# Router logits of a mixture-of-experts block computed from raw x and mixed by the condition blocks

**Profile.** How to read it: one execution, slowest core, us unless ns; L and a number is a source line. 1 busy time by engine, 2 the same in 40 slices (tenths; PEclk the granted TensorE clock), 3 DMA queues, 4 the chain that set the end, 5 groups by cost and what they waited for, 6 DMA issues and landing times.

```text
span 295.7 us, 4454 instructions
## 1 busy us (share of the span) xinstructions
PE 288.3 (97%) x1264; PEld 232.2 (79%) x1264; DVE 187.7 (63%) x263; ACT 115.7 (39%) x215; POOL 109.4 (37%) x73
## 2 busy tenths in 40 slices
PE   7699999999999999999999999999999999999995
PEld 7678878788888888888888888888888888888864
DVE  2878588866666556665665566665765566566453
ACT  2468445233433443334424432334334433434230
POOL 2000496442444334433443344333443344334420
PEclk9999999999999999999999999999999999999999
DMA  3631489544432334444332434444342434432003
GB/s 98 213 89 57 160 285 213 126 124 124 119 107 85 97 106 107 124 124 124 108 106 75 111 98 123 124 124 124 94 114 68 115 106 124 124 89 89 0 0 142
DMA packets 17600, 33.55 MB, mean 113 GB/s; under 512 B 2650, under 2 KB 8282, under 8 KB 17596
## 3 DMA queue, kind: packets, MB, share of 16 engines
q1 hardware_dynamic: 17548, 33.37, 39.9%
q0 software_dynamic: 48, 0.13, 0.2%
HBM read 32.18 MB, written 1.31 MB: 113 GB/s over the span
## 4 chain that ended last, share of the span: by engine, by line
PE 96%; DMA 2%; DVE 1%; issue 0%; DVEq 0%; POOLq 0%
PE acc L622 11%; PE gate_ps L623 10%; PE gate_ps L622 10%; PE gate_ps L624 10%; PE acc L623 10%; PE acc L624 10%; PE up_ps L622 10%; PE up_ps L623 10%; PE up_ps L624 10%; PE acc L633 1%; DMA gathered<-in_cond_w,table_row 1%; DVE turned L444 1%; PE acc L707 1%; DMA itok_sb<-in_itok 1%; PE acc L706 1%
## 5 line engine op out<-in xcount | busy, mean ns | idle before, releaser
L293 POOL TENSOR_TENSOR inter<-inter,route_bc 128x512 f32<-128x512 f32 x64 | 104.8, 1639 | 172.4 <-DVE inter L484 141.0
L484 DVE TENSOR_TENSOR inter<-silu_sb,up_ps 128x512 f32<-128x512 f32 x64 | 44.0, 688 | 78.7 <-PE up_ps L624 75.4
L334 ACT ACTIVATE silu_sb<-gate_ps 128x512 f32<-128x512 f32 x64 | 38.1, 597 | 104.3 <-PE gate_ps L624 104.3
L490 DVE TENSOR_TENSOR inter_lo<-inter,inter_hi 128x512 fp32r<-128x512 f32 x64 | 77.2, 1209 | 0.2 <-ACT inter_hi L341 0.2
L622 PE MATMUL gate_ps<-h_hi,gu_hi 128*128 128x512 f32 x128 | 50.9, 398 | 0.0
L622 PE MATMUL acc<-inter_hi,dp_hi 128*128 128x512 f32 x128 | 50.7, 396 | 0.0
L622 PE MATMUL up_ps<-h_hi,gu_hi 128*128 128x512 f32 x128 | 50.8, 397 | 0.0
L623 PE MATMUL gate_ps<-h_lo,gu_hi 128*128 128x512 f32 x128 | 50.7, 396 | 0.0
L624 PE MATMUL gate_ps<-h_hi,gu_lo 128*128 128x512 f32 x128 | 50.7, 396 | 0.0
L623 PE MATMUL up_ps<-h_lo,gu_hi 128*128 128x512 f32 x128 | 50.7, 396 | 0.0
L624 PE MATMUL up_ps<-h_hi,gu_lo 128*128 128x512 f32 x128 | 50.7, 396 | 0.0
(11 more groups left out here) (74 smaller groups left out, 199.4 us busy)
## 6 DMA issues: line engine op xcount, KB each, us to landing
route_bc<-routing_dram SPq DMA_DIRECT2D x60, 256.0 KB, 3.9
gu_raw<-in_gu_w SPq DMA_DIRECT2D x32, 256.0 KB, 3.4
dp_raw<-in_dp_w SPq DMA_DIRECT2D x32, 128.0 KB, 2.1
x_sb<-in_x SPq DMA_DIRECT2D x2, 512.0 KB, 3.6
route_bc<-routing_dram SPq DMA_DIRECT2D x8, 128.0 KB, 2.9
xt_sb<-in_x_t SPq DMA_DIRECT2D x1, 1024.0 KB, 6.8
out_t<-out_sb SPq DMA_DIRECT2D x3, 256.0 KB, 2.1
routing_dram<-route_t SPq DMA_DIRECT2D x2, 130.0 KB
```

Source lines behind the costliest of these rows:

```text
L293: pool.tensor_tensor(inter[:, j, :], inter[:, j, :], route_bc[:, s, half * HALF:(half + 1) * HALF], ALU.mult).then_inc(weighted, 1)
L334: act.activation(silu_sb[:, j % 2, :], gate_ps[:, j % 2, :], ACT.Silu).then_inc(silu_done, 1)
L484: dve.tensor_tensor(inter[:, j, :], silu_sb[:, j % 2, :], up_ps[:, j % 2, :], ALU.mult).then_inc(gated, 1)
L490: dve.tensor_tensor(inter_lo[:, j, :], inter[:, j, :], inter_hi[:, j, :].bitcast(f32), ALU.subtract).then_inc(inter_ready, 1)
```

**Timings so far.**

| what | before |
|---|---|
| time, median of 3 runs (lowest to highest) | 298.85 us (298.17 to 300.1) |
| the profiled execution's own time, and its span | 297.22 us, 295.7 us |
| TensorE matmul busy, share of the span | 288.3 us, 97% |
| VectorE busy | 187.7 us, 63% |
| ScalarE busy | 115.7 us, 39% |
| GpSimd busy | 109.4 us, 37% |
| TensorE share of the chain of work that ended last | 96% |
| transfer of x transposed (`xt_sb`), one issue of 1,024 KB | 6.8 us from issue to landing |

**Reference program.**

```python
def cond(x, conditions, weights):          # x (32, 32, 256), weights (200, 32, 32)
    w = weights[conditions]
    return jnp.einsum('bct,bcd->bdt', x, w)          # h, per batch entry

def ffn(h, gate_w, gu_w, dp_w, ...):
    x = h.reshape(1024, 256)
    logits = x @ gate_w.T                            # 64 experts
    topv, topi = jax.lax.top_k(logits, 8)
    W = zeros.at[...].set(softmax(topv))
    gu = jnp.einsum('nh,eih->nei', x, gu_w)
    inter_w = silu(gate) * up * W[:, :, None]
    out = jnp.einsum('nei,ehi->nh', inter_w, dp_w)
    return out + sigmoid(x @ sh_gate1_w.T) * sh_out  # one shared expert
return x + ffn(cond(x, itok, cond_weights))
```

**Modification.** The transposed x, already used for the last addition, is loaded first instead of during the expert loop, in two halves ahead of the first half of x. `score_channels` multiplies it by the raw router weights in plain float32, which gives channels by 66 numbers in the two `up_ps` banks; ScalarE copies them to `mixed`. `logits` multiplies each block of `mixed` by its `diag` block and so gives tokens by 66 directly. The twelve matmuls on the split h, the split of the router weights, the two copies of the transposed logits and the eight transposes are gone. `logits(1)` stands where the second transposition stood. The warm-up matmuls go from 16 to 8.

```diff
-WARM_UP = 16
+WARM_UP = 8
...
+        mixed = sb("mixed", [128, GROUPS, LOGITS])
...
+            def load_xt(half):
+                n = slice(half * HALF, (half + 1) * HALF)
+                sp.dma_start(xt_sb[:, :, n], x_t[:, n].rearrange("(k p) n -> p k n", p=128)).then_inc(xt_in[half], 16)
+
+            load_xt(0)
+            load_xt(1)
             load_x(0)
             sp.wait_ge(gather_in, 16)
             load_x(1)
...
-            sp.dma_start(xt_sb[:, :, :], x_t.rearrange("(k p) n -> p k n", p=128)).then_inc(xt_in, 16)
...
         def _(act):
-            act.wait_ge(rw_in, 16)
-            act.activation(rw_hi[:, :, :], rw_raw[:, :, :], ACT.Copy).then_inc(rw_hi_ready, 1)
+            for half in range(2):
+                act.wait_ge(mixed_ps_ready, half + 1)
+                act.activation(mixed[:, 4 * half:4 * half + 4, :],
+                               up_ps[:, half, 0:4 * LOGITS].rearrange("p (b e) -> p b e", b=4), ACT.Copy
+                               ).then_inc(mixed_ready, 1)
...
-            logit_t_copy(0)
             shared_split_gu()
-            logit_t_copy(1)
...
-            dve.wait_ge(rw_hi_ready, 1)
-            dve.tensor_tensor(rw_lo[:, :, :], rw_raw[:, :, :], rw_hi[:, :, :].bitcast(f32), ALU.subtract
-                              ).then_inc(rw_ready, 1)
...
+            def score_channels(half):
+
+                pe.wait_ge(xt_in[half], 16)
+                for b in range(4):
+                    n = slice((4 * half + b) * 128, (4 * half + b + 1) * 128)
+                    for k in range(KC):
+                        mm = pe.matmul(up_ps[:, half, b * LOGITS:(b + 1) * LOGITS], xt_sb[:, k, n], rw_raw[:, k, :],
+                                       start=k == 0, stop=k == KC - 1)
+                mm.then_inc(mixed_ps_ready, 1)
...
             def logits(half):
 
-                for k in range(KC):
-                    pe.wait_ge(h_ready, 2 * half + k + 1)
-                    n = slice(half * HALF, (half + 1) * HALF)
-                    mm = passes(acc[0:LOGITS, half, :], rw_hi[:, k, :], rw_lo[:, k, :], h_hi[:, k, n], h_lo[:, k, n],
-                                k == 0, k == KC - 1)
-                mm.then_inc(logit_t_ps_ready, 1)
-
-            def logits_transpose(half):
-
-                pe.wait_ge(logit_t_ready, half + 1)
+                pe.wait_ge(mixed_ready, half + 1)
+                pe.wait_ge(h_ready, 2 * half + 2)
                 for b in range(4):
-                    n = slice((4 * half + b) * 128, (4 * half + b + 1) * 128)
-                    mm = pe.transpose(acc[:, 2 + half, b * LOGITS:(b + 1) * LOGITS], logit_t[:, n],
-                                      ident[0:LOGITS, 0:LOGITS])
+                    mm = pe.matmul(acc[:, 2 + half, b * LOGITS:(b + 1) * LOGITS], diag[:, 4 * half + b, :],
+                                   mixed[:, 4 * half + b, :], start=True, stop=True)
                 mm.then_inc(logits_ready, 1)
...
+            pe.wait_ge(rw_in, 16)
+            score_channels(0)
+            score_channels(1)
             condition(0)
             condition(1)
-            pe.wait_ge(rw_ready, 1)
             logits(0)
-            logits(1)
-            logits_transpose(0)
             pe.wait_ge(gu_ready, 1)
             product(0, 0, 0, gate_ps, gate_done)
-            logits_transpose(1)
+            logits(1)
             product(0, 0, 1, up_ps, up_done)
```

More of the change, by code:

```diff
@@ L70, in adaln_moe_kernel @@
         rw_raw = sb("rw_raw", [128, KC, LOGITS])
-        rw_hi = sb("rw_hi", [128, KC, LOGITS], f32r)
-        rw_lo = sb("rw_lo", [128, KC, LOGITS], f32r)
+        mixed = sb("mixed", [128, GROUPS, LOGITS])
         top8 = sb("top8", [128, BLOCKS, TOP])
@@ L78, in adaln_moe_kernel @@
         route = sb("route", [128, BLOCKS, EXPERTS + 1])
-        logit_t = sb("logit_t", [LOGITS, TOKENS])
         route_t = sb("route_t", [EXPERTS + 1, TOKENS])
@@ L116, in adaln_moe_kernel @@
         rw_in = sem("rw_in")
-        xt_in = sem("xt_in")
+        xt_in = [sem(f"xt_in{h}") for h in range(2)]
         gu_in = [sem(f"gu_in{s}") for s in range(2)]
@@ L130, in adaln_moe_kernel @@
         h_ready = sem("h_ready")
[L131 to L134, removed]
+        mixed_ps_ready = sem("mixed_ps_ready")
+        mixed_ready = sem("mixed_ready")
         logits_ready = sem("logits_ready")
@@ L349, in h_split @@
                                    ).then_inc(h_hi_ready, 1)
[L351 to L354, removed]
             def route_t_copy(half):
@@ L608, in _ @@
                 inter_split(PAIRS // 2 - 1, j)
-            dve.wait_ge(xt_in, 16)
+            for half in range(2):
+                dve.wait_ge(xt_in[half], 16)
             for half, k, cols in PIECES:
```

**Estimate beforehand.** TensorE was taken to set the time from the first condition product on, and the gather chain before it. A gain of 0.8 us and a gather delay of 0.5 us gave -0.3 us: 298.5 us, within 296.6 to 300.8.

**Outcome.** New time over old: 1.0136, so slower.

| what | before | after |
|---|---|---|
| time, median of 6 runs (lowest to highest) | 298.8 us (297.5 to 300.1) | 302.88 us (301.93 to 303.43) |
| the profiled execution's own time, and its span | 297.22 us, 295.7 us | 301.93 us, 299.8 us |
| TensorE matmul busy | 288.3 us, 97% | 291.3 us, 97% |
| VectorE, ScalarE, GpSimd busy | 187.7, 115.7, 109.4 us | 186.9, 115.0, 109.4 us |
| issue to landing of the transposed x | 6.8 us for one transfer of 1,024 KB | 5.1 us (median) for two of 512 KB |

The change makes the kernel slower: 1.0136 of the time before, 95% interval 1.0104 to 1.0168, or 4.1 us. The change was to take work off TensorE, and TensorE is busy 3.0 us longer.

A forecast was written before the change was run, and what follows sets the result against it.

The forecast's parts named there:

- Scoring raw x costs nothing if it ends by 9.73 us: Before the condition product: TensorE waits for the gather chain until 9.73 us, so scoring fits the idle time at no cost.
- Twelve matmuls and eight transposes go (3.3 us), eight plain matmuls come (1.0 to 1.9 us): On the router path: 3.3 us removed, 1.0 to 1.9 us added; TensorE's work falls by about 1.9 us.
- Most of that gain doesn't arrive: At the third gate product, which needs the bank the first gating frees: 0.16 us of slack, about 0.8 us gained.
- The gather shares the DMA engines with the early transfers: At the start: 1 MB more transfers ahead of or beside the gather delay it by 0.5 us, at most about 2.
- the strongest way to end slower: Gather queues some 2.5 us behind transposed x, lower clock costs 1.5 us or more: about 302 us; slower by over 1%: 0.10.
- the slower case: In the condition products: halved warm-up and gaps around scoring leave TensorE at its lower clock, 1.5 us or more; slower: 0.10.
- the router's way: Splits, top 8, exponentials and silu before the first gating: shortens only by two idle times, 0.37 and 0.29 us; about 0.8 gained.

The follow-up runs named there:

- The trace with the gather undisturbed: The change with scoring fed from the identity matrix and the transposed x loaded in the expert loop again, against the kernel before: 297.69 us, ratio 0.9992.

**Why the prediction was wrong.**

Predicted were 298.5 us, within 296.6 to 300.8; measured were 302.88 us. The main cause of the slower time is the gather of the condition matrices, which came 3.0 us later. It went from 2.98 to 5.97 us because 1.5 MB of transfers instead of 0.5 MB were issued ahead of it. With only those transfers moved to the front of the old kernel and 32 warm-up matmuls instead of 16, that kernel went from 298.01 to 301.73 us; with all the new matmuls but no early transfers it took 297.69; with 1.0 MB ahead of the gather it took 299.25.

- Scoring raw x costs nothing if it ends by 9.73 us, when the condition product used to start: the scoring did cost nothing, but by luck. It could not start before the transposed x had landed, at 6.43 us, took 4.83 us and ended at 11.26. It was hidden only because the late gather held the condition product until 12.73.
- Twelve matmuls and eight transposes go (3.3 us), eight plain matmuls come (1.0 to 1.9 us): right in size. The trace with the gather undisturbed has 0.81 us from the first logit matmuls to the product behind them (13.75 to 14.56), and the same for the second half (16.04 to 16.85), 1.6 us together.
- Most of that gain doesn't arrive, since the third gate product needs the first gating; about 0.8 us is left: right in mechanism and nearly in size. Between the start of the condition product and the third gate product 0.94 us were gained with the early transfers left out, and TensorE waited 0.4 us for that gating.
- The gather shares the DMA engines with the early transfers, so it is delayed by 0.5 us, at most 2: this is the step that failed. The traces show no sharing while the backlog lasts: none of the 48 packets of the gather moved between 5 and 7.5 us, while 673 of the other queue did. The 2.7 us of extra transfers at 395 GB/s, which the prediction had worked out and then cut to 0.5, were near the size of the delay of 2.99 us. That the gather queues behind the transposed x for some 2.5 us stood in the prediction too, as the strongest way to end slower, with 0.10 for all slower outcomes; no row was given for the choice of 0.5 us. The Trainium skill, "DMA: Bandwidth & Descriptors", section "Issuing engines are not separate DMA queues", says that transfers started by different engines run on the same 16 DMA engines and interleave; here no packet of the gather went among the others from 5 to 7.5 us, and the measurement decides. A sign of it was in the trace of the kernel before: the last of x had gone at 5 us and all of the gather went between 5 and 6.
- The clock was put only into the slower case, at 1.5 us or more with a total near 302 us. In two traces of the change this happened: the condition product took 5.24 us in one and 6.75 in the other, against 3.81, at a granted clock of 0.50. But it does not explain the median: four of the six executions have a mean clock of 0.999 and took 302.76 to 303.43 us, where the two in which it fell took 301.93 and 302.95. The cause given, the halved warm-up with gaps around the scoring, is not enough either: with 16 warm-up matmuls the kernel took 302.31 us, and in its trace the clock fell in the 2.2 us idle before the condition product, where the kernel before stood idle for 2.4 us at full clock. With ten dummy matmuls between scoring and condition product (and 16 warm-ups) the kernel took 300.85 us against 302.43 for the change on the same chip. So the two together are worth 1.6 us; what makes the clock fall, and what the executions at 0.999 lose, stays open.
- The corrected sum, for the traced executions: -0.95 for the router's way, +3.00 for the gather, +1.43 for the clock, +0.6 for later waits for `inter_lo`: +4.1 us, the difference of the two spans, 299.8 - 295.7. The first term is what the others leave, and the 0.94 us gained without the early transfers agree with it. The prediction had no term for the last one.

**What to carry to other kernels.**

Before a transfer is moved to the front of a kernel, look for a small transfer on the chain that leads to the first work, here a 0.13 MB gather, and count all bytes issued ahead of it as its delay, at the measured rate. Work that is hidden in idle time is free only in engine time: its operands are fetched in time that something else may need. And check the granted clock of the first product behind a wait of TensorE: here it was 0.50 in some executions and 1.00 in others, and dummy matmuls in the wait, with 16 warm-ups, took 1.6 us off.

**What the runs showed of the hardware.**

The gather through the software queue waited for the bytes of the hardware queue that lay ahead: 2.98, 4.71 and 5.97 us from start to landing with 0.5, 1.0 and 1.5 MB of x and transposed x. In other executions with 1.5 MB it took 6.13, 6.25 and 6.37 us.

The clock's fall was not the same from execution to execution. An idle time of TensorE of 2.4 us ahead of the condition product left the clock at 1.00 in the profiled execution before, 2.2 us ended in a granted clock of 0.50 in the change with 16 warm-ups, and in the change itself it fell at about 9 us while the scoring ran. Of 19 executions of the kernel before on one chip, the 8 with a mean clock of 0.992 to 0.994 took 298.78 to 299.9 us and the 11 with 0.998 or more 297.16 to 298.21 us. That is about 1.7 us between the two groups. The Trainium skill, "TensorE: Matmul & The Clock Gate", Part 1, says that the number of slow matmuls at the start varies between runs of the same kernel; the runs here show that the mean clock and the time vary, and none of the 8 slower executions was traced, so their slow matmuls are not counted.

The early warm-up matmuls start 7 in a microsecond and the later ones 11, while the clock column reads 1.00 in both. These are windows of the kernel before:

```profile
4.00:5.00 1.00, 1.00 (x7) 1.00 (x6) 0.00 (x0) 0.00 (x0) 0.51 (x1) 1.00 0.73 257
...
6.00:7.00 1.00, 1.00 (x11) 1.00 (x11) 0.55 (x1) 0.00 (x0) 0.00 (x0) 1.00 0.00 0
```

So that column doesn't show the first slow stretch of an execution. Whether it misses slow stretches elsewhere, as in the executions with a mean of 0.999, no run here tells.
